# Slot tables of a mixture of experts built by one-hot products instead of scatters through memory, and the first expert's weights prepared earlier

### What does this kernel compute?

```python
x = x + xattn(layernorm(x), ctx)          # 16 heads, softmax
h = x + self_attention(layernorm(x))      # 16 heads, softmax
n = layernorm(h)                          # 4096 tokens x 256
logits = n @ wr                           # 8 experts
top1, top2 = argmax, second argmax
loc1 = cumsum(m1) - 1                     # place of a token in its first expert
loc2 = cumsum(m2) - 1 + m1.sum(0)         # second choices come behind all first ones
# each expert has C = 1024 slots; tokens beyond are dropped
buf[top1, s1] = n ; buf[top2, s2] = n
y = (relu(buf @ w1 + b1) @ w2 + b2) * 0.8
out = x + h + g1 * y[top1, s1] + g2 * y[top2, s2]
```

### Which lines change?

1. No tables in device memory. Each slot number is split into its low 7 bits and the rest. For each token column and choice one engine writes a row of 128 that is 1 where a counter equals the low part, and a row of 64 that holds the token's number plus 1 where the counter equals the high part. TensorE multiplies the two blocks (fp32), which gives a batch's share of both tables in PSUM, and VectorE adds it to `slot_ids` in SBUF one iteration later. Pool writes the rows for batches 0 to 14, VectorE for batch 15.
2. Choosing between the two tables after the loop is done on 128 partitions, without transposes.
3. The first expert's weights are loaded at the end of iteration 15 and split in iteration 16: ScalarE copies at its start, VectorE subtracts in its fourth part. The second expert's weights are loaded after the gates are stored.

```diff
+        def slot_rows(eng, signal):
+            for t in range(TT):
+                for a in range(2):
+                    eng.tensor_scalar(hot_lo[:, t, a, :], count_up[:, :], slot_at[:, 0, t, a:a + 1], None, ALU.is_equal)
+                    last = eng.tensor_scalar(hot_hi[:, t, a, :], count_up[:, 0:NI], slot_at[:, 1, t, a:a + 1],
+                                             tok_f[:, t:t + 1], ALU.is_equal, ALU.mult)
+            last.then_inc(signal, 1)
...
+        def pe_slots(pe, o):
+            for a in range(2):
+                for t in range(TT):
+                    last = pe.matmul(o[:, a * NI:(a + 1) * NI], hot_lo[:, t, a, :], hot_hi[:, t, a, :],
+                                     start=t == 0, stop=t == TT - 1)
+            return last
...
         def pe_ranks(pe, i):
...
+            if has(b - 1):
+                pe.wait_ge(slots_ready, b)
+                pe_slots(pe, o[:, P:P + 2 * NI])
             pe.wait_ge(masks_ready, b + 1)
...
             pe.matmul(Dn[1][:, 0:16], ones_b[:, :], macc[:, :], start=True, stop=True).then_inc(cnt_full, 1)
-            pe.wait_ge(ids_sel, 1)
-            pe.transpose(Dn[0][:, 0:NI], tabf[:, 0, :], ident[0:NI, 0:NI])
-            pe.transpose(Dn[0][:, NI:2 * NI], tabf[:, 1, :], ident[0:NI, 0:NI]).then_inc(idsT_full, 1)
+            pe.wait_ge(slots_ready, B)
+            pe_slots(pe, Dn[0][:, 0:2 * NI]).then_inc(slots_full, 1)
...
             # ScalarE, body(i)
                 xt_out(i, 0)
+                if is_late(i):                  # i == 16
+                    weights(0, 0)
                 P3bT(i)
...
             # VectorE, ranks(b, 0)
+                    if has(b - 1):
+                        dve.tensor_tensor(slot_ids[:, :, :], slot_ids[:, :, :],
+                                          dense("ranks")[:, P:P + 2 * NI].rearrange("p (a n) -> p a n", a=2), ALU.add)
...
             # VectorE, ranks(b, 2)
-                    if not first(b):
-                        dve.wait_ge(scattered, b * 64)
-                    link(dve.tensor_copy(tok_i[:, :], tok_f[:, :]))
-                    link(dve.tensor_scalar(tok_f[:, :], tok_f[:, :], float(S), None, ALU.add))
-                    dve.tensor_copy(slot_u[:, :, :], slot[:, :, :]).then_inc(slots_ready, 1)
+                    link(dve.tensor_copy(slot_u[:, :, :], slot[:, :, :]))
+                    dve.tensor_scalar(slot_lohi[:, 0, :, :], slot_u[:, :, :], P - 1, None, ALU.bitwise_and)
+                    link(dve.tensor_scalar(slot_lohi[:, 1, :, :], slot_u[:, :, :], 7, None, ALU.logical_shift_right))
+                    dve.tensor_copy(slot_at[:, :, :, :], slot_lohi[:, :, :, :]).then_inc(slots_split, 1)
+                    if isinstance(b, int) and b == B - 1:
+                        dve.wait_ge(slots_split, B)
+                        dve.wait_ge(tok_next, B - 1)
+                        slot_rows(dve, slots_ready)
...
             # VectorE, body(i)
                 y_out_T(i, 1)
                 lnx_stats(i + 2)
+                if is_late(i):
+                    weights(0, 0)
...
             # VectorE, after the loop
-            dve.wait_ge(ld_tab, 16)
-            dve.wait_ge(ld_tab2, 16)
-            dve.wait_ge(pool_b, 3)
             dve.wait_ge(cnt_full, 1)
             link(dve.tensor_copy(cnt[:, :], Dn[1][:, 0:16]))
...
+            link(dve.tensor_tensor(first_own[:, :].rearrange("p (e c) -> p e c", e=E),
+                                   slot_pos[:, :].rearrange("p (e c) -> p e c", e=E), over(cnt[:, 0:E], E), ALU.is_lt))
+            dve.wait_ge(slots_full, 1)
+            link(dve.tensor_tensor(slot_ids[:, :, :], slot_ids[:, :, :],
+                                   Dn[0][:, 0:2 * NI].rearrange("p (a n) -> p a n", a=2), ALU.add))
+            link(dve.tensor_tensor(ids_f[:, :], slot_ids[:, 0, :], slot_ids[:, 1, :], ALU.subtract))
+            link(dve.tensor_tensor(ids_f[:, :], ids_f[:, :], first_own[:, :], ALU.mult))
+            link(dve.tensor_tensor(ids_f[:, :], ids_f[:, :], slot_ids[:, 1, :], ALU.add))
+            link(dve.scalar_tensor_tensor(ids_m[:, :], ids_f[:, :], 0.0, spare_id[:, :], ALU.is_equal, ALU.mult))
+            link(dve.scalar_tensor_tensor(ids_f[:, :], ids_f[:, :], -1.0, ids_m[:, :], ALU.add, ALU.add))
...
-            weights(0, 0)
             xt_split(0, 0)
             gates()
...
             # Pool
-            def scatter(b, t):
+            def slots(b):
+                if not has(b) or isinstance(b, int) and b == B - 1:
+                    return
+                hold(pool, slots_split, b + 1)
+                if not first(b):
+                    hold(pool, tok_next, b)
+                slot_rows(pool, slots_ready)
                 hold(pool, slots_ready, b + 1)
...
+                pool.tensor_scalar(tok_f[:, :], tok_f[:, :], float(S), None, ALU.add).then_inc(tok_next, 1)
...
                 norm_p(i, 0)
-                scatter(i - 3, 0)
+                slots(i - 3)
                 norm_p(i, 1)
-                scatter(i - 3, 1)
...
             # SyncE, body(i)
                 place_shifts(i, 0)
+                if is_late(i + 1):
+                    sp.wait_ge(*is_full("v11", B - 1))
+                    load_w(0)
...
             # SyncE, after the loop
-            load_expert(0, 0)
-            load_expert(1, 1)
+            load_b(0, 0)
+            load_b(1, 1)
             sp.wait_ge(gates_ready, 1)
             sp.dma_start(gates_d.rearrange("(p c) a -> p (c a)", p=P), gate[:, :, :].rearrange("p c j -> p (c j)"))\
                 .then_inc(gates_stored, 16)
+            load_w(1)
```

More of the change, by code:

```diff
@@ L65, in xattn_moe @@
     qk_d = [nc.dram_tensor(f"self_{n}_rows", (H, 3, SD, S), F32).ap() for n in "qk"]
-    slot_d = [nc.dram_tensor(f"slot_tokens_{j}", (E * C, 1), I32).ap() for j in range(2)]
     whole = ExitStack()
@@ L89, in xattn_moe @@
         g2c, b2c = keep("g2c", [P, KD]), keep("b2c", [P, KD])
+        NI = E * C // P
+        count_up, slot_pos, spare_id = keep("count_up", [P, P]), keep("slot_pos", [P, NI]), keep("spare_id", [P, NI])
+        slot_ids = keep("slot_ids", [P, 2, NI])
         part_a = ExitStack()
@@ L131, in xattn_moe @@
         my = sa("shift_rows", [P, S])
-        spare_ids, no_ids = (OY[:, k, 0:E * C // P].bitcast(I32) for k in range(2))
         by_tile = sa("by_tile", [P, 4, TT])
@@ L144, in xattn_moe @@
         slot, oob = L2[:, :, 0:2], L2[:, :, 2:4]
-        slot_u = sa("slot_u", [P, TT, 2], U32)
-        tok_i = sa("tok_i", [P, TT], I32)
+        slot_u = sa("slot_u", [P, TT, 2], I32)
+        slot_lohi, slot_at = sa("slot_lohi", [P, 2, TT, 2], I32), sa("slot_at", [P, 2, TT, 2])
+        hot_lo, hot_hi = sa("hot_lo", [P, TT, 2, P]), sa("hot_hi", [P, TT, 2, NI])
         part_a.close()
@@ L155, in xattn_moe @@
         w1s, w2s = sc("w1s", [P, KD, F]), sc("w2s", [P, FT, D])
-        W1 = [(sc(f"W1h{k}", [P, KD, F], F32R), sc(f"W1l{k}", [P, KD, F], F32R)) for k in range(2)]
-        W2 = [(sc(f"W2h{k}", [P, FT, D], F32R), sc(f"W2l{k}", [P, FT, D], F32R)) for k in range(2)]
+        W1, W2 = [], []
+        for k in range(2):
+            W1.append((sc(f"W1h{k}", [P, KD, F], F32R), sc(f"W1l{k}", [P, KD, F], F32R)))
+            W2.append((sc(f"W2h{k}", [P, FT, D], F32R), sc(f"W2l{k}", [P, FT, D], F32R)))
         b1e = [sc(f"b1e{k}", [P, FT]) for k in range(2)]
@@ L169, in xattn_moe @@
         Ra = sc("route_all", [P, B, TT, 16])
[L170 to L173, removed]
+        first_own, ids_f, ids_m = (sc(n, [P, NI]) for n in ("first_own", "ids_f", "ids_m"))
         cnt = sc("cnt", [P, 2 * E])
@@ L187, in xattn_moe @@
         pool_consts, pool_rest = sem("pool_consts"), sem("pool_rest")
-        zeroed = [sem("table0_zeroed"), sem("table1_spare")]
-        spare_zeroed, spare_ready = sem("spare_zeroed"), sem("spare_ready")
+        spare_zeroed = sem("spare_zeroed")
         bias_full, bias_ready = sem("bias_full"), sem("bias_ready")
@@ L214, in xattn_moe @@
         route_link, masks_ready, macc_ready = sem("route_link"), sem("masks_ready"), sem("macc_ready")
-        slots_ready = sem("slots_ready")
-        scattered = sem("scattered")
+        slots_ready, slots_split, tok_next = sem("slots_ready"), sem("slots_split"), sem("tok_next")
         def split(src, w):
@@ L276, in iterations, with is_late @@
                 body(i)
+        def is_late(i):
+            return isinstance(i, int) and i == B
         def has(b):
@@ L615, in pe_ranks @@
             wait_dense(pe, "ranks", i)
+            o = dense("ranks")
+            if has(b - 1):
+                pe.wait_ge(slots_ready, b)
+                pe_slots(pe, o[:, P:P + 2 * NI])
             pe.wait_ge(masks_ready, b + 1)
@@ L637, in pe_biases @@
             last.then_inc(bias_full, 1)
-        cnt_full, idsT_full = sem("cnt_full"), sem("idsT_full")
-        xt_hi, pool_link, pool_b2, ld_tab2 = (sem(n) for n in (
-            "xt_hi", "pool_link", "pool_b2", "ld_tab2"))
+        cnt_full, slots_full = sem("cnt_full"), sem("slots_full")
```

(102 more changed lines are left out.)

17 lines of the change are left out of this document (removed).

### What does the profiler show before the change?

How to read it: one execution, slowest core, us unless ns; L and a number is a source line. 1 busy time by engine, 2 the same in 40 slices (tenths; PEclk the granted TensorE clock), 3 DMA queues, 4 the chain that set the end, 5 groups by cost and what they waited for, 6 DMA issues and landing times.

```text
span 1706.6 us, 36660 instructions
## 1 busy us (share of the span) xinstructions
PE 1579.7 (93%) x12007; PEld 1266.2 (74%) x12007; DVE 999.6 (59%) x2345; ACT 921.6 (54%) x2422; POOL 946.2 (55%) x1018
## 2 busy tenths in 40 slices
PE   5999999999999999999999999988661999999996
PEld 4777777777777777777777777765431999999996
DVE  4455667667666666767667666665433555555542
ACT  3554656556565555656556465553221666666652
POOL 3455555565555546555565555554113677777764
PEclk9999999999999999999999999998655999999998
DMA  4102212123121222212123121222204344444332
GB/s 122 66 22 85 85 42 88 48 72 105 38 83 41 87 70 68 87 41 86 47 72 101 42 79 35 82 67 66 81 21 143 86 98 98 103 99 96 50 45 26
DMA packets 131872, 122.44 MB, mean 72 GB/s; under 512 B 32832, under 2 KB 122816, under 8 KB 131776
## 3 DMA queue, kind: packets, MB, share of 16 engines
q1 hardware_dynamic: 115392, 104.33, 19.9%
q0 software_dynamic: 16384, 16.86, 6.0%
HBM read 69.89 MB, written 42.60 MB: 66 GB/s over the span
## 4 chain that ended last, share of the span: by engine, by line
PE 80%; DVE 8%; issue 4%; ACT 3%; DMA 2%; POOL 1%; SPq 1%; DVEq 0%; POOLq 0%; ACTq 0%
PE dense L353 8%; PE dense L354 7%; PE dense L355 7%; PE scores L429 7%; PE dense L554 7%; PE attn_out L510 6%; PE dense L361 5%; PE scoresT L473 4%; PE attn_out L528 3%; PE scoresT L490 3%; DVE self_neg_max L1214 3%; PE attn_out L353 3%; PE attn_out L354 3%; PE attn_out L355 3%; PE scores L448 2%
## 5 line engine op out<-in xcount | busy, mean ns | idle before, releaser
L1667 POOL TENSOR_SCALAR P_rows<-P_rows,rcx 128x256 f32<-128x256 f32 x512 | 466.2, 927 | 243.1 <-DVE rcx L1222 242.6
L900 ACT ACTIVATE P_rows<-scores,neg_max 128x256 f32<-128x256 f32 x512 | 235.9, 473 | 92.4 <-DVE neg_max L1206 92.4
L1206 DVE TENSOR_REDUCE neg_max<-scores 128x2 f32<-128x512 f32 x256 | 165.0, 687 | 114.5 <-PE scores L429 114.4
L1214 DVE TENSOR_REDUCE self_neg_max<-scores 128x2 f32<-128x512 f32 x256 | 164.2, 684 | 78.5 <-PE scores L448 78.1
L924 ACT ACTIVATE PT<-scoresT 128x512 f32<-128x512 f32 x256 | 139.1, 598 | 54.4 <-PE scoresT L490 53.1
L1538 DVE TENSOR_TENSOR Hl<-hid,Hh 128x512 fp32r<-128x512 f32 x128 | 86.0, 693 | 137.9 <-ACT Hh L1082 137.9
L909 ACT ACTIVATE PT<-scoresT 128x512 f32<-128x512 f32 x128 | 77.2, 603 | 162.9 <-PE scoresT L473 162.9
L1736 POOL DMA_INDIRECT out_rows<-ys,idx x64 | 113.5, 1773 | 48.3 <-DVE ys L1554 30.3
L429 PE MATMUL scores<-KT,QT 64*128 64x256 f32 x1024 | 137.0, 385 | 3.5 <-DVE self_neg_max L1214 1.4
L510 PE MATMUL attn_out<-PT,Vx 128*64 128x256 f32 x1024 | 139.6, 394 | 0.0
L473 PE MATMUL scoresT<-ident,P_rows 128*128 128x128 f32 x1024 | 136.5, 276 | 0.1
(11 more groups left out here) (246 smaller groups left out, 4346.0 us busy)
## 6 DMA issues: line engine op xcount, KB each, us to landing
self_q<-self_q_rows SPq DMA_DIRECT2D x128, 96.0 KB, 2.6
self_k<-self_k_rows SPq DMA_DIRECT2D x128, 96.0 KB, 2.5
self_q_rows<-q_parts_hi SPq DMA_DIRECT2D x64, 128.0 KB
self_k_rows<-k_parts_hi SPq DMA_DIRECT2D x64, 128.0 KB
w1s<-in_L_ffn_w SPq DMA_DIRECT2D x8, 1024.0 KB, 5.3
w2s<-in_L_ffn_w SPq DMA_DIRECT2D x8, 1024.0 KB, 8.0
xt<-in_x SPq DMA_DIRECT2D x16, 256.0 KB, 3.4
ct<-in_ctx SPq DMA_DIRECT2D x16, 256.0 KB, 2.6
```

What stands on the lines that cost most here:

```text
L900: last = act.activation(PN[:, r, s, q, :], bank(Sn[s])[:, q, :], ACT.Exp, bias=nm[:, q, h:h + 1], accum_out=den[:, r, 2 * s + q:2 * s + q ...
L1206: dve.tensor_reduce(nm[:, :, 2 * t + s], bank(Sn[s]), AX_X, ALU.max, negate=True)\
L1214: dve.tensor_reduce(nmy[:, :, HT * (t // 4) + 4 * s + t % 4], bank(Sn[s]), AX_X, ALU.max, negate=True).then_inc(scores_free[s], 1)
L1667: last = pool.tensor_scalar(PN[:, t % 2, s, q, :], PN[:, t % 2, s, q, :], rcx[:, t % 2, 2 * s + q:2 * s + q + 1], None, ALU.mult)
```

### How long did it take before?

| | before |
|---|---|
| median of 3 runs | 1708.84 us (1708.64 to 1709.24) |
| the profiled execution, its time | 1708.31 us |
| the profiled execution, its span | 1706.6 us |
| TensorE matmuls busy | 1579.7 us (93%) |
| VectorE busy | 999.6 us (59%) |
| ScalarE busy | 921.6 us (54%) |
| Pool busy | 946.2 us (55%) |
| scatters of token numbers (L1631) on Pool | 64, 64.8 us busy |
| loads of w1 and w2, 1 MB each, median from issue to landing | 5.3 us and 8.0 us |
| chain that ended last, by engine | PE 80%, DVE 8%, issue 4%, ACT 3%, DMA 2%, POOL 1% |

### What did the forecast say?

TensorE was taken to bound the kernel almost everywhere (93% busy), but to wait between its halves. 1708.8 - 15.7 + 6.5 + 3.5 + 1 = 1704.1 us, 8 in 10 between 1698 and 1710; faster 0.58, same 0.31, slower 0.11.

### Faster or slower?

The edit hardly moved the run time (+0.3%).

| | before | after |
|---|---|---|
| median | 1709.04 us (1707.03 to 1710.96, 6 runs) | 1714.86 us (1711.71 to 1716.64, 6 runs) |
| ratio after / before, 95% interval | | 1.003 [1.002, 1.0041] |
| the profiled execution, time / span | 1708.31 / 1706.6 us | 1716.57 / 1714.8 us |
| TensorE matmuls busy | 1579.7 us | 1597.0 us |
| VectorE / ScalarE / Pool busy | 999.6 / 921.6 / 946.2 us | 1002.0 / 921.5 / 946.6 us |

The account below looks back on a forecast made before the run.

Parts of the forecast that it names:

- Hand-over: -15.7 us: Between the kernel's halves: id table 10.7 us earlier, gathers unstretched and competing with fewer loads another 5 us; -15.7 us.
- Eight such took 0.95 us: In the loop: four fp32 products per batch with 128x128 weights, 0.5 us each iteration, 13 times on TensorE; +6.5 us.
- ScalarE stands there in program order until about 1192: In the drain: the first expert's copies behind late loads hold ScalarE, then two exponentials before its step at 1193.17; +3.5 us.
- The strongest counter-case: ScalarE's wait for the late load not hidden behind the layer norm, 8 us, and VectorE subtractions in full; about 1713 us.
- The VectorE subtractions: First expert's subtractions on VectorE, moved into the drain; in the case for the other side they cost their whole 4.6 us.
- The second expert's load: Now behind the gates; it may cost 1 us.

### Why was the prediction wrong?

**The main cause of the measured outcome.** 1704.1 us was forecast, 1714.86 measured. The change's one gain, 14.9 us between the two halves, is used up inside the first half by 8.5 us for the new products (7.4 in the steady loop, 0.4 and 0.7 in iterations 15 and 17) and 9.2 us in iteration 16, where TensorE and VectorE wait for ScalarE and it waits for the early weights; 3.5 us was forecast there. On top comes a stop of TensorE in the second half that has nothing to do with the work on slots or weights. The new instructions move the top of the second half's loop within TensorE's program, from place 57 to place 188 of a 256-instruction block, and there the one jump back to it stops TensorE for 4.2 us. It then runs at the lower clock level for some microseconds: 7.0 us in all (392.09 us against 385.07 from the first group to the end). The place is shown both ways: with 56 idle-time products (112 instructions) put ahead of the loop the changed kernel took 1709.29 instead of 1714.86 us (1.0008 [0.9997, 1.0018] of the kernel before), and with 65 (130 instructions) the kernel before took 1716.74 instead of 1708.61 us (1.0053 [1.0035, 1.0071]). Neither loss alone decides: with the stop left in and ScalarE's weight copies moved to where they don't wait, the changed kernel took 1708.97 us (1.0001 [0.9991, 1.0011]). Each cure alone brings it level with the kernel before.

Point by point:

- *"Hand-over: -15.7 us"*, for the table chain replaced by one-hot products and the weights gone from it: right. The gain is 14.9 us, measured from ScalarE's last copy of self attention output to its second copy for the first expert group. The id table took 7.8 us from the last slot cast instead of 17.7 (-9.9, forecast -10.7), and from the table to expert 0's data it was 4.7 us quicker (9.86 us between the starts of the last table step and of the second set of transposes, 14.55 before; forecast -5), as the gathers were neither stretched nor crowded.
- *"Eight such took 0.95 us ... so 0.5 us each iteration ... +6.5 us."* The mechanism, four products per batch on the engine that bounds the loop, was right: TensorE is idle for under 0.9 of 73 us, before and after. The size was off. The eight in the router's row are four fp32 products, each recorded twice, so the price was 0.95 us (0.88 up to the start of the next product). The period grew by 0.69 us (73.24 to 73.93), and doing the products twice added another 0.9. Where the first four gave back some 0.2 us was not isolated. 8.5 us in all instead of 6.5.
- *"ScalarE stands there in program order until about 1192, then two exponentials must pass before its step at 1193.17 ... +3.5 us."* This is the step that failed: the wait's overlap. ScalarE's own delay was as forecast. The loads were issued at 1186.6 and 1187.0 and ScalarE was free at 1197.7, 12.5 us after its last step of iteration 15 had ended; iteration 16 begins 6.2 us later than in the kernel before, so this is 1191.5 on that kernel's clock. But the sum took most of the wait to be hidden behind the layer norm on VectorE, and doesn't show how it comes to 3.5 us. It isn't hidden: the router's steps stand ahead of the next layer norm in VectorE's program order, they wait for the logits, and the logits wait for ScalarE's affine step (L948), which comes right behind the weight copies. The changed kernel's timeline shows VectorE's idle time:

```profile
1198.77 1.85 PE L618 MATMUL dense<-wrs,affine_T 128*128 128x8 f32 x8 [7.97 <-ACT affine_T L948]
...
1200.66 0.17 DVE L1321 COPY route<-dense 128x16 f32<-128x16 f32 x1 [7.99 <-PE dense L618]
...
1201.49 0.75 DVE L1144 BATCH_NORM_STATS2 ln_st<-rows 128x6 f32<-128x256 f32 x2
```

  TensorE and VectorE both stood for 8 us, and iteration 16 grew by 9.2; its products are in that (1.97 us at the lower clock, 0.8 to 2.0 us of growth in the kernels with the slots and without this wait). With the two copies moved behind the K projection and everything else kept, the iteration took 57.4 us instead of 65.8 and the kernel 1708.97 us. The strongest counter-case had named just this, 8 us of wait not hidden, and was judged too unlikely. The size depends on the rest of the kernel: put into the kernel before by itself, the same wait made iteration 16 only 4.6 us longer. Why is not shown, and the padded kernel before, whose iteration 16 is unchanged, took 1.5 us less for it, so a microsecond or two there says little.
- *"The VectorE subtractions"* (4.6 us in the counter-case) cost little: with only ScalarE's copies moved later they are still there and iteration 16 is 0.8 us above that of the kernel before, products included.
- *"The second expert's load ... may cost 1 us."* Nothing of it can be seen: with the stop taken away by the padding, the stretch from the first group to the end is 385.35 us against 385.07.
- Not in the sum at all, 7.0 us: the stop at the jump back. The second half was taken to stay as it was. No row of the kernel before points to the stop, since its jump costs nothing (four transposes in 0.60 us behind the last product, no idle time).

Sum by the profiles: -1.6 (start, not explained, within what the other kernels show) + 8.5 + 9.2 - 14.9 + 7.0 = +8.2 us, the difference of the spans. The difference of the medians is 5.8 us; the profiled execution was among the slower ones of the changed kernel.

What tells the places apart can be read from the instruction queue and the loop's length. The loop is about 1,670 instructions long, counted in the compiled program; the source agrees, with 8 groups of 100 products, each with its weight load. From place 57 or 44 it ends in its seventh block of 256 (57 + 1,670 is under 1,792), from place 187 or 188 it reaches an eighth. With seven blocks (the kernel before, with the early weights alone, with the products twice, and the changed kernel padded) there is no packet of the instruction queue between 1510 and 1590 us, in the second pass, and no stop. With eight (the other four kernels) there are 5 or 6 packets in these 80 us, and the stop. So the code of the first pass was used again where it lay in seven blocks and had to be fetched again where it lay in eight. That is a reading of eight kernels and four places; the border itself was not looked for by moving the place in small steps, and why a fetch holds TensorE up twice, with three or four transposes between, stays open.

The Trainium skill, "Runtime: NRT & Kernel Launch", section on instruction fetch mechanics, says that an engine's code streams through its own transfer queue in 16 KiB blocks of 256 instructions, and that a taken branch to code outside the window forces a fetch before execution can go on. The 16.4 KB packets, the ten extra ones and the idle time at the jump agree with it. It doesn't say that the target's place within a block decides whether the stop shows; that is what the two padded kernels showed. Its sentence has a window of two blocks, and this differs from what was measured: in the kernel before, a jump back over some 1,670 instructions took neither a packet nor idle time.

A kernel with both cures, the copies later and the padding, was not run; by the two medians it should lie near 1703 us (1714.86 - 5.9 - 5.6), if the two are independent, and that is an estimate.

### What carries over to other kernels?

When a loop with a long body is in an engine's program, look at the first microseconds behind its jump back, and at the packets of the instruction queue, in every version: idle time put down to "issue" between instructions that belong together need be no property of the work. Here 112 instructions of padding ahead of the loop removed it; a loop body short enough to lie in seven blocks wherever it starts should do as well, which was not tried. Before work that waits for a load is put into an engine's program, follow not only that engine but every engine that waits for it, in their own program order, until one has idle time. And check what a count in a row means by counting the calls in the source once.

### What did the runs show of the hardware?

- The jump back to the second loop cost TensorE nothing with the loop's first instruction at place 57 or 44 of a 256-instruction block (no packet of the instruction queue in the second pass), and 4.2 to 4.3 us of idle time at place 188 (2.24 + 1.97, 1.62 + 2.71 and 1.91 + 2.27 us in three kernels, each time with three transposes between). With the clock at 1.2 GHz behind it the stretch to the end grew by 7.0 to 7.3 us against the kernel before; at place 187, in the kernel before with padding, the idle time was 5.35 us (2.62 + 2.73) and the growth 9.5. Without a stop this stretch took 385.1 to 386.7 us.
- An fp32 product is recorded as two (an fp32 transpose as one). Four products of 128x128 weights and 64 columns take 1.00 us from first start to end at 2.4 GHz and 1.97 us at 1.2 GHz, of which the weight loads fill 1.78; with 8 columns four take 0.95 us. So eight times the columns made little difference here.
- The same one-hot row of 128x128 fp32 elements took 0.28 us on VectorE and 0.61 us on Pool.
